# Right-side maxima inside their head pair, context keys weighed for 1024 queries at once, row sums on column quarters

**Profiler page.** How to read it: one execution, slowest core, us unless ns; L and a number is a source line. 1 busy time by engine, 2 the same in 40 slices (tenths; PEclk the granted TensorE clock), 3 DMA queues, 4 the chain that set the end, 5 groups by cost and what they waited for, 6 DMA issues and landing times.

```text
span 837.0 us, 12969 instructions
## 1 busy us (share of the span) xinstructions
PE 806.2 (96%) x4354; PEld 492.8 (59%) x4355; DVE 485.8 (58%) x905; ACT 341.4 (41%) x652; POOL 327.0 (39%) x252
## 2 busy tenths in 40 slices
PE   8999988999999999999999999999999999999987
PEld 5444344545545554555454456666557999999544
DVE  4877777776676767777663376647212333433334
ACT  3545364465656555655655321131112333333110
POOL 3000034466665656465666743310661000000463
PEclk9999999999999999999999999999999999999998
DMA  3105600000000000000002002491521232322343
GB/s 114 36 29 182 227 1 1 14 14 14 14 9 7 14 14 14 15 15 14 14 17 74 13 25 63 145 325 64 183 89 64 94 94 89 93 90 79 89 131 95
DMA packets 54117, 55.99 MB, mean 67 GB/s; under 512 B 10666, under 2 KB 49204, under 8 KB 54068
## 3 DMA queue, kind: packets, MB, share of 16 engines
q1 hardware_dynamic: 50980, 46.96, 17.9%
q0 software_dynamic: 3072, 8.39, 3.1%
q10 hardware_dynamic: 16, 0.00, 0.0%
HBM read 36.60 MB, written 18.67 MB: 66 GB/s over the span
## 4 chain that ended last, share of the span: by engine, by line
PE 89%; ACT 4%; DVE 2%; POOL 1%; issue 1%; DVEq 1%; DMA 0%; ACTq 0%; POOLq 0%
PE bank L914 14%; PE bank L1062 13%; PE bank L888 11%; PE bank L762 11%; PE bank L1125 10%; PE bank L1077 7%; PE bank L842 5%; PE bank L1134 5%; PE bank L897 4%; ACT prob L1238 3%; PE bank L968 2%; PE bank L826 2%; PE bank L923 2%; PE bank L1115 1%; POOL acc L680 1%
## 5 line engine op out<-in xcount | busy, mean ns | idle before, releaser
L1238 ACT ACTIVATE prob<-bank,zero 128x512 f32<-128x512 f32 x256 | 158.7, 691 | 103.8 <-PE bank L897 103.2
L1446 DVE TENSOR_REDUCE mx<-bank 128x1 f32<-128x512 f32 x256 | 164.4, 686 | 54.2 <-PE bank L842 53.9
L680 POOL TENSOR_TENSOR acc<-acc,prob 128x1024 f32<-128x1024 f32 x64 | 152.1, 2377 | 26.4 <-ACT prob L1238 19.2
L914 PE MATMUL bank<-prob,vn 128*64 128x512 f32 x576 | 134.2, 601 | 0.6 <-DVE on L1511 0.6
L1062 PE MATMUL bank<-xfT,w12s 128*128 128x512 f32 x256 | 115.8, 596 | 1.8 <-DVE yn L1594 1.1
L724 POOL DMA_INDIRECT slot_result<-slot_results,posi x32 | 30.5, 954 | 165.6 <-DMA slot_results<-yo 147.0
L1125 PE MATMUL bank<-xsT,w_slot 128*128 128x128 f32 x752 | 91.9, 275 | 1.0 <-ACT xsT L1327 1.0
L1125 PEld LDWEIGHTS bank<-xsT,w_slot 128*128 128x128 f32 x752 | 89.2, 191 | 6.0 <-ACT xsT L1327 1.6
L686 POOL TENSOR_TENSOR acc<-acc,tail 128x1024 f32<-128x1024 f32 x16 | 38.1, 2381 | 109.9 <-DVE tail L1494 109.9
L1062 PEld LDWEIGHTS bank<-xfT,w12s 128*128 128x128 f32 x256 | 48.7, 192 | 51.8 <-issue 48.4
L914 PEld LDWEIGHTS bank<-prob,vn 128*64 128x64 f32 x576 | 37.2, 136 | 67.8 <-issue 46.0
(11 more groups left out here) (171 smaller groups left out, 1105.1 us busy)
## 6 DMA issues: line engine op xcount, KB each, us to landing
w12r<-in_L_ffn_routed_w SPq DMA_DIRECT2D x32, 256.0 KB
slot_rows<-zrow SPq DMA_DIRECT2D x47, 128.0 KB, 1.9
xsl<-slot_rows SPq DMA_DIRECT2D x47, 128.0 KB, 2.1
slot_results<-yo SPq DMA_DIRECT2D x47, 128.0 KB, 1.7
w3r<-in_L_ffn_routed_w SPq DMA_DIRECT2D x16, 256.0 KB
rec<-row_sum_reciprocals SPq DMA_DIRECT2D x28, 128.0 KB, 2.8
xin<-in_x SPq DMA_DIRECT2D x16, 128.0 KB, 2.1
w12s<-in_L_ffn_shared_w SPq DMA_DIRECT2D x2, 1024.0 KB, 7.0
```

Of the source, the lines that this page charges most:

```text
L680: g.tensor_tensor(acc[:, m % 2, :, :], acc[:, m % 2, :, :], prob[:, (n + kt) % PROBS, :, :], ALU.add).then_inc(summed, 1)
L914: last = mm_(bank[O_BANK][rows, :], vn[:, kt, b, (2 * j + h) * DH:(2 * j + h + 1) * DH], prob[:, n % PROBS, h, :], start=(kt == 0), stop=( ...
L1238: a(prob[:, n % PROBS, h, :], bank[2 * (n % 2) + h][:, :], ACT.Exp, bias=bias).then_inc(probs_ready, 1)
L1446: v.tensor_reduce(mx[:, h, t, c:c + 1], ring_bank(u)[:, :], AX.X, ALU.max).then_inc(ring_used, 1)
```

**Timings so far.**

| what | value |
| --- | --- |
| median of 3 runs | 833.82 us (833.03 to 834.02) |
| profiled execution | 838.75 us, span 837.0 us |
| TensorE (matmul) busy | 806.2 us, 96% of the span |
| VectorE, ScalarE, GpSimd busy | 485.8, 341.4, 327.0 us |
| chain that ended last | TensorE 89%, ScalarE 4%, VectorE 2%, GpSimd 1% |

**Reference program.**

```python
# attention: 8 heads of 64; keys = 64 masked context rows + the 1024 rows themselves
q = l2norm(latents @ Wq) * q_scale
k, v = split(concat([x, latents]) @ Wkv);  k = l2norm(k) * k_scale
sim = einsum('bhid,bhjd->bhij', q, k) * 8.0
sim = where(full_mask, sim, -finfo.max)
attn = softmax(sim, axis=-1)
out = layer_norm(einsum('bhij,bhjd->bhid', attn, v) @ Wo)
x = x + out
# feed-forward: shared SwiGLU of 1024 hidden units + top 2 of 16 experts (256 hidden units each)
x = x + shared(layernorm(x)) + routed(layernorm(x))
```

**Modification.**

- The score rounds of the right-hand 512 queries (rounds 8 to 15, and a masked round of their own) are taken in the first half of the pair that uses them, and those of the left-hand queries (0 to 7, and a masked round) in the second half of the pair ahead. The negated maxima are turned twice in a pair, once for each half.
- The context keys' 64 rows are repeated on both partition halves: the exponentials of the left queries are kept on partitions 0 to 63 and those of the right queries on 64 to 127 of one buffer, which is weighed in one step of four 64 x 64 products. A pair then has 18 scored slots and 17 weighed ones, and the weighed values of the two chunks lie in two banks, one of which changes places with a bank of the ring.
- The row sums of a pair (two chunks x two heads) are made in one step of four products of 32 columns each, into the four column quarters of one bank; reciprocals are made and repeated once per pair.
- In the last pair, one weighing of a phase is moved between its scores, and the first two output projections come after the pair's last phase.

The core of the diff (the ring's bookkeeping, the waits and GpSimd's order of additions are left out; GpSimd makes 13 additions per pair, where it made 12, and VectorE three, one of them on 64 partitions, where it made four):

```diff
+BOTH = TQ
 SLOTS = CH * TK
+HELD = SLOTS - 1
+SCORED = ((0, 1, 2), (3, 4, 5), (6, 7, 8), (9, 10, 11), (12, 13, 14), (15, 16, 17))
+WEIGHED = ((14, 15, 16), (0, 1, 2), (3, 4, 5), (6, 7, 8), (9, 10), (11, 12, 13))
+PHASES = len(SCORED)
 PROBS = 2 * BATCH
 TURNS = 5
-LAST = 3
-ADDS = TK - LAST
+ADDED = {0: 1, 1: 1, 2: 2, 3: 3, 4: 4, 5: 5, 9: 6, 10: 6, 8: 7, 11: 9, 12: 10, 13: 11, 14: 12}
+LEFT_SUMMED, SUMS = 8, 13
+TAIL_ADDED = {6: 1, 7: 1, 8: 2, 15: 3, 16: 3}
+LEFT_TAIL, TAILS = 2, 3
...
+    LEFT_MASKED = CH * TQ
+    RIGHT_MASKED = LEFT_MASKED + 1
+    NEG_AT = {0: 0, PHASES // 2: 1}
+    OWN_TURNS = {(0, 0): (Q_RIGHT,)}
+    NEXT_TURNS = {(1, 3): (K_LEFT,), (3, 0): (Q_LEFT,), (3, 3): (K_RIGHT, K_CTX)}
+    OWN_ROUNDS = {0: ((), (8,), (9,), (10,)), 1: ((11,), (12,), (13,), ()), 2: ((14,), (15,), (RIGHT_MASKED,), ())}
+    NEXT_ROUNDS = {3: ((), (0,), (2,), ()), 4: ((4,), (6,), (1,), (3,)), 5: ((5,), (7,), (LEFT_MASKED,), ())}
...
-        def weigh(n):
-
-            m, kt = divmod(n, TK)
-            i = m // CH
...
+        def weigh(i, s):
+
+            n = HELD * i + s
             b, j = divmod(i, PAIRS // B)
-            pe.wait_ge(probs_ready, 2 * (n + 1))
+            pe.wait_ge(probs_ready, probs_to(i, s))
             if n == 0:
                 pe.wait_ge(v_used, late_count(TQ - 1))
-            if kt == 0:
-                if m == NCH - 1:
-                    pe.wait_ge(o_ready, m)
-                else:
-                    wait(pe, o_kept, m)
+            if s == 0:
+                wait(pe, o_kept, 2 * i)
+            if s == BOTH:
+                ring_slot("o", i)
+                for c, keys in enumerate((LOW, HIGH)):
+                    for h, rows in enumerate((LOW, HIGH)):
+                        last = mm_(o_bank(i, c)[rows, :], vn[keys, TQ, b, (2 * j + h) * DH:(2 * j + h + 1) * DH],
+                                   prob[keys, n % PROBS, h, :], start=(c == 1), stop=(c == 0))
+            else:
+                c, kt = divmod(s - (s > BOTH), TQ)
+                for h, rows in enumerate((LOW, HIGH)):
+                    last = mm_(o_bank(i, c)[rows, :], vn[:, kt, b, (2 * j + h) * DH:(2 * j + h + 1) * DH],
+                               prob[:, n % PROBS, h, :], start=(s == 0), stop=(s == HELD - 1))
+            last.then_inc(pv_done, 1)
+
+        def total_pair(i):
+
+            dst = ring_slot("sums", i)
+            pe.wait_ge(summed, SUMS * (i + 1))
+            for c in range(CH):
+                for h in range(2):
+                    q = 2 * c + h
+                    last = mm_(dst[q * QROWS:(q + 1) * QROWS, :], ones_r[:, 0:QROWS].bitcast(F32), acc[:, c, h, :],
+                               start=True, stop=True)
+            last.then_inc(ring_made, 1)
...
         def stage_b(i):
 
             more = i + 1 < PAIRS
-            turn_neg(i)
-            for f in range(CH * PHASES):
-                for turn in phase_turns(i, f):
-                    turn_heads(*turn)
-                places = phase_rounds(i, f)
-                for one in places[0]:
-                    piece_round(*one)
-                for a in range(BATCH):
-                    score_slot(i, BATCH * f + a)
-                    if i == 0 and f == LATE_NEG and a == 0:
-                        turn_late_neg()
-                    for one in places[a + 1]:
+            for f, slots in enumerate(SCORED):
+                weighed = [(i if f else i - 1, s) for s in WEIGHED[f] if f or i]
+                if f in NEG_AT:
+                    turn_neg(i, NEG_AT[f])
+                for a in range(len(slots) + 1):
+                    if not more and f >= PHASES // 2 and a == BATCH - 1:
+                        weigh(*weighed.pop(0))
+                    for one in place_rounds(i, f, a):
                         piece_round(*one)
-                for a in range(BATCH):
-                    n = SLOTS * i + BATCH * (f - 1) + a
-                    if n >= 0:
-                        weigh(n)
-                if f == PHASES:
-                    total(2 * i)
+                    for turn in place_turns(i, f, a):
+                        turn_heads(*turn)
+                    if a < len(slots):
+                        score_slot(i, slots[a])
+                for one in weighed:
+                    weigh(*one)
                 if f == 0 and i:
-                    total(2 * i - 1)
-                if not more and f > PHASES:
-                    project_o(f - PHASES - 1)
+                    total_pair(i - 1)
+                if not more and f == 4:
+                    total(NCH - 2)
+            if not more:
+                project_o(0)
 
         for i in range(PAIRS):
             stage_b(i)
-        for a in range(BATCH):
-            weigh(SLOTS * PAIRS - BATCH + a)
+        for s in WEIGHED[0]:
+            weigh(PAIRS - 1, s)
+        project_o(1)
+        total(NCH - 1)
         project_o(EARLY)
-        total(NCH - 1)
...
+            held = HELD * i + s - (s > BOTH)
+            old = held - PROBS
...
+            if s in (BOTH, BOTH + 1):
+                rows, bias = (LOW, HIGH)[s - BOTH], maskf[:, i // (PAIRS // B):i // (PAIRS // B) + 1]
+            else:
+                rows, bias = slice(0, P), zero[:, :]
             for h in range(2):
                 act.wait_ge(scores_made, 2 * n + h + 1)
-                a(prob[:, n % PROBS, h, :], bank[2 * (n % 2) + h][:, :], ACT.Exp, bias=bias).then_inc(probs_ready, 1)
...
+                a(prob[rows, held % PROBS, h, :], bank[2 * (n % 2) + h][rows, :], ACT.Exp, bias=bias[rows, :])\
+                    .then_inc(probs_ready, 1)
...
+            for f, slots in enumerate(SCORED):
+                if f in NEG_AT:
+                    keep_neg(i, NEG_AT[f])
+                for a in range(len(slots) + 1):
+                    if f == 1 and a == BATCH and i:
+                        invert_sums(i - 1)
+                    if f == 3 and a == BATCH:
+                        v.drain()
+                        add_both(i)
+                        if i:
+                            divide(2 * i - 2)
+                    for one in place_rounds(i, f, a):
                         reduce_round(*one)
-                if f == PHASES and not more:
-                    divide(2 * i)
-                for m, first in ((2 * i - 1, 0), (2 * i, PHASES)):
-                    if f == first + 1 and 0 <= m < NCH - 2:
-                        invert_sums(m)
-                    if f == first + 2 and 0 <= m < NCH - 2:
-                        divide(m)
-            if more:
-                negate(i + 1)
+                    for turn in place_turns(i, f, a):
+                        split_heads(*turn)
+                if f == 2:
+                    negate(1)
+                    add_two(i, 6, 0)
+                if f == 4 and i:
+                    divide(2 * i - 1)
+                if f == 5:
+                    if more:
+                        negate(0)
+                    else:
+                        v.drain()
+                        divide(NCH - 2)
+                    add_two(i, BOTH + 7, LEFT_SUMMED)
```

More of the change, by code:

```diff
@@ new lines, in build, with place_turns, place_rounds, probs_to @@
+    NEXT_ROUNDS = {3: ((), (0,), (2,), ()), 4: ((4,), (6,), (1,), (3,)), 5: ((5,), (7,), (LEFT_MASKED,), ())}
+    def place_turns(i, f, a):
+        after = NEXT_TURNS.get((f, a), ()) if i + 1 < PAIRS else ()
+        return [(i, g) for g in OWN_TURNS.get((f, a), ())] + [(i + 1, g) for g in after]
+    def place_rounds(i, f, a):
+        if f in OWN_ROUNDS:
+            return [(i, r) for r in OWN_ROUNDS[f][a]]
+        return [(i + 1, r) for r in NEXT_ROUNDS[f][a]] if i + 1 < PAIRS else []
+    def probs_to(i, k):
+        return 2 * (SLOTS * i + k + (k >= BOTH) + 1)
@@ L338, in build, with ring_freed, made_to, turned_to @@
     ring_put("turn", 0, K_CTX)
-    ring_rounds(0, (1, 3, 5, 7, MASKED_ROUND))
+    ring_rounds(0, (1, 3, 5, 7, LEFT_MASKED))
     for i in range(PAIRS):
-        ring_put("neg", i)
-        for f in range(CH * PHASES):
-            for turn in phase_turns(i, f):
[L344 to L348, removed]
+        for f, slots in enumerate(SCORED):
+            if f in NEG_AT:
+                ring_put("neg", i, NEG_AT[f])
+            for a in range(len(slots) + 1):
+                for j, r in place_rounds(i, f, a):
                     ring_rounds(j, (r,))
-            if f == PHASES:
-                ring_put("sum", 2 * i)
+                for turn in place_turns(i, f, a):
+                    ring_put("turn", *turn)
+            if BOTH in WEIGHED[f]:
+                ring_put("o", i)
             if f == 0 and i:
-                ring_put("sum", 2 * i - 1)
-    ring_put("sum", NCH - 1)
[L356 to L362, removed]
+                ring_put("sums", i - 1)
+            if i == PAIRS - 1 and f == 4:
+                ring_put("sum", NCH - 2)
+    ring_put("y", 0)
+    ring_put("y", 1)
+    ring_put("sum", NCH - 1)
+    def ring_freed(*key):
```

(164 more changed lines are left out.)

203 lines of the change are left out of this document (75 added, 128 removed), and 3 rows, old and new, of the table FIRST_ROUNDS.

**Outcome.** The kernel now needs 1.5% less time.

The kernel takes 820.55 us (median of 4 runs, 819.99 to 821.29) against 833.42 us before: a ratio of 0.9845, 95% interval 0.9832 to 0.9858, 12.9 us less. The forecast was 820 us.

What follows compares the result with a forecast made beforehand. TensorE was taken to bound the attention, busy 45.33 of 46.10 us in one pair. Savings of 14 + 9 - 4 - 3 = 16 us, less 2 for hand-overs, gave 820 us, range 811 to 831.

Steps and rivals of the forecast that it cites:

- TensorE's work shrinks by 14 us: Attention, eight pairs: weighing the context once saves 0.93 us a pair, one row sum for two about 1.0; 14 us counted.
- 4 us come on top for second turns of the maxima and more changes of kind: TensorE in the attention: a second turn of the maxima, about 0.3 us a pair, and more matmul-kind changes add 4 us.
- The waits shrink by 9 us: 3 in the middle pairs, 6 in the first and the last.: TensorE's waits: those for exponentials mostly go in six middle pairs, about 3 us; first and last pairs lose about 6.
- The hand-overs in the middle of a pair look covered, but may cost 2 us.: Mid-pair, right-hand maxima and the exchanged bank: weighings seem to cover them, but a few us possible; 2 us taken off.
- The two projections moved behind the last phase cost 3 us.: Attention's end: two output projections of 3.72 us move, VectorE's normalising starts later, the feed-forward stalls about 3 us more.

**Why the prediction was right.**

The main cause is that TensorE, which was busy for all but 16 us of the attention and set its length, has less to do. Four products on quarters of its array take 1.0 us, about as long as two on halves (0.93 us busy in a weighing, 0.96 us in a row sum). At these prices, weighing the context once for all 1024 queries saves 0.85 us in each pair of heads (two weighings of 0.93 us became one of 1.01), and making a pair's four row sums at once saves 0.92 us in seven pairs (two sums of 0.96 us became one of 1.00): 13.2 us in all. In the trace the busy time of all weighings and row sums fell by 11.2 us, from 150.7 to 139.5, since the weighings that are left became a little longer on average. With the context's four products taken apart by another weighing, and the row sums' four likewise, TensorE's busy time rose by 15.8 us (796.2 to 812.0) and the kernel took 845.0 us, where the kernel before took 833.2 us beside it. Part of that is waits that these edits made. But even the 15.8 us alone would put the changed kernel at about 836 us, an estimate from 820.55 + 15.8. So the products side by side carry the gain; the other parts of the change come to about nothing in sum, which is worked out from these numbers and not measured in a run of its own.

Step by step, against what the prediction said:

- *TensorE's work shrinks by 14 us, and 4 us come on top for second turns of the maxima and more changes of kind: 10 us net.* Right: its busy time in the eight pairs fell by 9.5 us (370.83 to 361.35). Both parts were counted somewhat high: weighings and row sums fell by 11.2 us, and 1.7 us net came on top, of which the second turns are 2.4 us (2.8 to 5.2).
- *The waits shrink by 9 us: 3 in the middle pairs, 6 in the first and the last.* Too low: about 14.6 us of the old waits went, and 5.4 us of new ones, told in the next point, leave 9.2 us less standstill (16.16 to 6.96 us). The first pair alone lost 5.8 us (7.31 to 1.47 us of standstill); it no longer makes the next pair's right-hand rounds too, and VectorE's busy time in it fell from 41.70 to 31.91 us. In the six middle pairs the waits for exponentials were 5.0 us and went whole, where 3 had been counted of 0.8 us a pair.
- *The hand-overs in the middle of a pair look covered, but may cost 2 us.* Too low, and for a reason that was not seen. New waits of 5.4 us came: 3.7 us in six pairs for the spread negated maxima, at the pair's start and not in its middle, and 1.7 us for GpSimd's sum in the last pair. Runs explain the first; the second was not followed up. At a pair's end VectorE adds up two exponentials before it spreads the next maxima. That addition took 1.22 us before the change, while GpSimd waited for it. Now GpSimd adds without a break beside it, and the two hold each other up: the addition takes 2.87 us in six of the eight pairs, and GpSimd's longest went from 2.40 to 3.28 us. With the addition replaced by a reduction of the same length that reads one tensor, that instruction took 1.21 to 1.22 us every time, these waits were gone, and the kernel took 814.2 us (its row sums were then incomplete).
- *The two projections moved behind the last phase cost 3 us.* Mis-sized: the end of the attention became 5.6 us longer in the profiled executions (13.91 to 19.48 us). TensorE waits 4.11 us for the second normalised tile, and the records behind the wait run at a lower granted clock (0.71 on average over the next 9.8 us, with 0.50, the lower of its two levels, 1.2 GHz, in the first 5 us), 9.96 us for 16 that took 7.4. With the wait filled by thirty products that nothing reads the 16 took 7.39 us and the kernel 818.4 us, 2.15 us less, so 2.6 us of the 5.6 is the clock and not VectorE. In other runs with the same wait that part was 1.1 to 1.3 us. That the wait comes from the moved projections is read from the order of the work; no run put them back.

The forecast was 14 us less and 12.9 us were measured. The waits that went were undercounted (14.6 us, against 9), and so were those that came and the end together (11 us, against 5). That these two errors balanced is luck; the term of TensorE's work (9.5 us net, against 10) was sized well, and its mechanism is the one that the runs bear out.

On the products side by side, the Trainium skill, page "TensorE: Matmul & The Clock Gate", part 3 on packing small matmuls, says that tiles at different row and column positions run concurrently; the trace agrees, with 1.01 us for four products of 64 x 64 and 1.00 us for four of 128 x 32.

On the two engines, the Trainium skill, page "SBUF — State Buffer", section "Who interferes with whom", says that a VectorE instruction with two SBUF inputs contends with a GpSimd instruction that reads SBUF and that one with a single input outside the two-port modes does not; the runs agree for these two instructions, with 2.87 us at most for the one and never over 1.222 us for the other. The negation of the maxima, which reads one tensor, is held up too (up to 2.30 us); no run here shows in which mode it ran.

**What to carry to other kernels.**

Where TensorE is the limit, look for products that leave rows or columns of the array empty and issue those that fill it one behind the other: the pay here was 0.9 us for each pair of products saved, and putting another weighing between them lost it. An engine that looks idle for a quarter of the time, as VectorE did, can still decide: what counts is which of its instructions run beside GpSimd's, and with 1 us of TensorE work more per pair the kernel lost another 1 us per pair, most of it in waits for VectorE, whose instructions had become longer. And a long wait of TensorE should be priced with the slower records that can come after it, not only by its own length: here 1.1 to 2.6 us came on top of 4.1.

**What the runs showed that had not been expected.**

Lengthening TensorE's work by 7.7 us (the context's products taken apart) cost 16.1 us. In its trace the division of the weighed values met GpSimd's additions and took 1.434 us on average in place of 0.744, and the reductions behind it came late; no run tested that by itself. Moving one addition of VectorE behind the spreading of the maxima removed six waits of 0.6 us and made six others, 13.8 us in all and up to 2.5 us each, and the kernel took 837.9 us. Even a tiny instruction is caught: the negation of the maxima, 8 elements per partition (16 in most pairs before), took 0.17 us in every pair before the change and up to 2.30 us after it, where it ended as GpSimd's running addition did. In the run with the addition moved, the five waits of 2.4 us were each followed by a granted clock of 0.52 to 0.57 over the next 3.5 to 3.9 us, nearly all of it at the lower level, while its wait of 1.60 us was followed by 1.00. The wait of 4.1 us that was filled with products was followed by 1.00 as well.
